# Causal attention: the fifth row tile's scores are placed 128 columns later in their PSUM banks

## The chip, the cores and the metric

The kernel runs on one core of a Trainium2 chip. The metric is the device time of one execution in microseconds (us); lower is better. The kernel before was timed three times: 2104.12, 2101.65 and 2104.04 us, median 2104.04 us. A fourth execution was recorded by the profiler; all rows below come from it.

## The reference

The program is a chain of residual blocks on an input of 4 sequences x 1024 tokens x 128 channels, in float32. Six blocks follow each other; the change touches the fifth only.

```python
x = x + 0.5 * _L0_ffn_ref(_layernorm(x), ...)
x = x + _L0_attn_ref(_layernorm(x), ...)        # convolution and a selective scan
x = x + 0.5 * _L0_ffn_ref(_layernorm(x), ...)
x = x + 0.5 * _L1_ffn_ref(_layernorm(x), ...)   # 8 experts, top 2
x = x + _L1_attn_ref(_layernorm(x), ...)        # the block of this case
x = x + 0.5 * _L1_ffn_ref(_layernorm(x), ...)   # 8 experts, top 2

def _L1_attn_ref(x, gamma, w_qkv, w_out):       # 8 heads of 128
    l2 = jnp.sqrt(jnp.sum(x * x, axis=-1, keepdims=True))
    xn = x / jnp.maximum(l2, 1e-12) * scale_norm * gamma
    qkv = jnp.einsum('bnc,fc->bnf', xn, w_qkv).reshape(b, n, 3, HEADS, DIM_HEAD)
    q, k, v = (qkv[:, :, 0], qkv[:, :, 1], qkv[:, :, 2])
    sim = jnp.einsum('bihd,bjhd->bhij', q * scale_attn, k)
    sim = jnp.where(causal_mask, neg, sim)      # key j > query i is masked
    attn = jax.nn.softmax(sim, axis=-1)
    out = jnp.einsum('bhij,bjhd->bihd', attn, v)
    return jnp.einsum('bnf,cf->bnc', out.reshape(b, n, DIM_INNER), w_out)
```

## The kernel before

The phases run one after the other, with a barrier of all engines between them: a first phase for the first three blocks, then routing, experts and combination of the fourth block, a normalisation, `attention_phase`, a second normalisation, and routing, experts and combination of the last block.

`attention_phase` folds the weights first, so that per head the scores are y times x transposed (y is the projected input, `attn_y`, x the normalised input, `attn_xk`) and the values are already multiplied by the output weights. A sequence has 1024 tokens, that is 8 row tiles of 128 queries. Row tile i (0 to 7) needs the keys up to its own, (i + 1) x 128 of them. A loop runs 16 times, over the pairs of heads of the 4 sequences; one turn G has 16 steps s, 8 row tiles for each of two heads. So every row tile index occurs 32 times. Two steps are taken ahead: step s issues the scores of step s + 2, and the first two scores of all are issued ahead of the loop.

What TensorE does in step s, in this order: `scores` of step s + 2, `turn` (transposes of the probabilities of step s), `values` of step s - 1, and in every second step a projection for what comes next (`project_y` into `attn_y`, or `project_v`). VectorE takes the maximum of the scores (L1983), the reciprocal of the row sum (L2014), the copies of the transposed probabilities out of PSUM (L2020), and adds the result to x (L1992). ScalarE takes the exponential (L1945), and copies projections out (L1930, L1936).

`scores` works like this. A matmul writes at most 512 float32 columns, one PSUM bank, so a row of scores is cut at 512. Each stretch is computed by three matmuls (a high and a low part of y and x in three combinations, `PASSES`), accumulated in PSUM. A stretch is at least 256 columns wide: where fewer are wanted, the matmul computes keys beyond the row's own and nobody reads them. The operands are of the type float32r. Then one matmul in bfloat16 adds the causal mask to the last 128 columns (L1844). The tile `ps_s` holds two rows of scores of two banks each; even row tiles use the first, odd ones the second.

```python
for lo in range(0, n, CH):                 # n = (i + 1) * 128, CH = 512
    hi = min(lo + CH, n)
    wide = max(hi, lo + 2 * P)
```

For the row tiles 0 to 7 this makes stretches of 256, 256, 384, 512, 512 + 256, 512 + 256, 512 + 384 and 512 + 512 columns. The row tile 4 wants 640 columns and computes 768.

The engines wait for each other through semaphores: `scores` waits until the exponential of the row tile two before it is done (`probs_ready`), the maximum waits for the mask's matmul (`scores_ready`), the exponential for the maximum (`max_ready`), `turn` for the exponential and for a free half of `ps_t` (`pT_copied`), `values` for the copy of the transposed probabilities.

Of the kernel before, what the change touches and what calls it, by code (L numbers as in the profile page):

```python
# [12 lines left out]
ALU = mybir.AluOpType  # L13
ACT = mybir.ActivationFunctionType
AX = mybir.AxisListType

P = 128
B, L, D = 4, 1024, 128
NT = B * L // P
TB = L // P  # L20
CH = 512
# [1673 lines left out]
def attention_phase(nc, g, A):  # L1695
# [19 lines left out]
    with Scope(nc, "attn") as s_:  # L1715
        xk = s_.sb("xk", [P, 2, 2, L], F32R)
# [4 lines left out]
        y = s_.sb("y", [P, 2, 2, L], F32R)  # L1721
        v = s_.sb("v", [P, 2, TB, 2 * D])
        probs = s_.sb("probs", [P, 2, L])
        pT = s_.sb("pT", [P, 2, L])
        neg_max = s_.sb("neg_max", [P, 2])
        row_sum = s_.sb("row_sum", [P, 4])
        inv_sum = s_.sb("inv_sum", [P, 2])
        ident16 = s_.sb("ident16", [P, P], BF16)
        causal = s_.sb("causal", [P, P], BF16)
        ps_s = s_.ps("ps_s", [P, 2, L])  # L1730
# [24 lines left out]
        added = s_.sem("added")  # L1755
        block = s_.block()

        def sequence(G):

            return 0 if isinstance(G, int) else (G // PAIRS) % B  # L1760
# [44 lines left out]
        def _(pe):  # L1805
            def project_y(G, c, head, slot):


                pe.wait_ge(m_staged, head + 1)
                b = sequence(G)  # L1810
                for k, (one, two) in enumerate(PASSES):
                    last = pe.matmul(ps_p[:, :], m[:, slot, one, :], xk[:, b % 2, two, c * CH:(c + 1) * CH],  # L1812
                                     start=(k == 0), stop=(k == 2))
                last.then_inc(y_ready, 1)
# [13 lines left out]
            def scores(G, s, head, slot):  # L1828

                i = s % TB  # L1830
                t = G * STEPS + s

                pe.wait_ge(y_lo, 2 * head + i // 4 + 1)
                pe.wait_ge(probs_ready, t + 1)
                b = sequence(G)
                n = (i + 1) * P
                for lo in range(0, n, CH):

                    hi = min(lo + CH, n)
                    wide = max(hi, lo + 2 * P)  # L1840
                    for k, (one, two) in enumerate(PASSES):
                        pe.matmul(ps_s[:, i % 2, lo:wide], y[:, slot, one, i * P:(i + 1) * P],  # L1842
                                  xk[:, b % 2, two, lo:wide], start=(k == 0), stop=(hi < n and k == 2))
                pe.matmul(ps_s[:, i % 2, i * P:n], ident16[:, :], causal[:, :], start=False, stop=True)\  # L1844
                    .then_inc(scores_ready, 1)

            def turn(G, s):
# [30 lines left out]
            for h in range(H):  # L1878
# [3 lines left out]
                          start=True, stop=True)  # L1882
                last = pe.matmul(ps_s[:, 1, (h // 4) * CH:(h // 4 + 1) * CH][:, at], g.w_qkv[:, 2, w], g.w_o[:, w],
                                 start=True, stop=True)
# [16 lines left out]
            for s in range(2):  # L1901
                scores(0, s, 0, 0)
# [22 lines left out]
        @block.scalar  # L1925
        def _(act):
            def take_y(c, head, slot):

                act.wait_ge(y_ready, 2 * head + c + 1 + 4)
                act.activation(y[:, slot, 0, c * CH:(c + 1) * CH], ps_p[:, :], ACT.Copy).then_inc(y_hi, 1)  # L1930

            def take_v(G, c):

                act.wait_ge(v_ready, V_CHUNKS * G + c + 1 + 1)
                act.sem_inc(waited, 1)
                act.activation(v[:, G % 2, 2 * c:2 * c + 2, :].rearrange("p t c -> p (t c)"), ps_p[:, :], ACT.Copy)\  # L1936
                    .then_inc(v_copied, 1)

            def exponentials(G, s):
                t = G * STEPS + s  # L1940
                i = s % TB

                act.wait_ge(max_ready, t + 1)
                n = (i + 1) * P
                act.activation(probs[:, s % 2, 0:n], ps_s[:, s % 2, 0:n], ACT.Exp, bias=neg_max[:, s % 2:s % 2 + 1],  # L1945
                               accum_out=row_sum[:, s % 4:s % 4 + 1]).then_inc(probs_ready, 1)


            act.sem_inc(probs_ready, 2)

            act.wait_ge(folded, 1)
            act.activation(m_all[:, 0, :], ps_s[:, 0, :], ACT.Copy, scale=DH ** -0.5).then_inc(fold_hi, 1)
            act.activation(n_all[:, 0, :], ps_s[:, 1, :], ACT.Copy).then_inc(fold_hi, 1)
            for c in range(2):
                take_y(c, 0, 0)
            for c in range(V_CHUNKS):
                take_v(0, c)
            for s in range(2):
                exponentials(0, s)
            with act.Fori(0, B * PAIRS) as G:  # L1960
                for s in range(STEPS):

                    act.wait_ge(turned, UNITS * G + upto[s])
                    exponentials(G + (s + 2) // STEPS, (s + 2) % STEPS)
                    if s in projections:
                        kind, ahead, c = projections[s]
                        if kind == "y":
                            take_y(c, 2 * G + ahead, ahead % 2)
                        else:
                            take_v(G + 1, c)  # L1970

        @block.vector
        def _(dve):
            def rest_of_y(c, head, slot):

                dve.wait_ge(y_hi, 2 * head + c + 1)
                dve.tensor_tensor(y[:, slot, 1, c * CH:(c + 1) * CH], ps_p[:, :],
                                  y[:, slot, 0, c * CH:(c + 1) * CH].bitcast(F32), ALU.subtract).then_inc(y_lo, 1)

            def maxima(G, s):  # L1980

                dve.wait_ge(scores_ready, G * STEPS + s + 1)
                dve.tensor_reduce(neg_max[:, s % 2:s % 2 + 1], ps_s[:, s % 2, 0:(s % TB + 1) * P], AX.X, ALU.max,  # L1983
                                  negate=True).then_inc(max_ready, 1)

            def add(G, s):
                t = G * STEPS + s

                dve.wait_ge(inv_ready, t + 1)
                dve.wait_ge(pv_ready, t + 3)  # L1990
                x = g.x[:, (G // PAIRS) * TB + s % TB, :]
                dve.scalar_tensor_tensor(out=x, in0=ps_o[:, 0:D], scalar=inv_sum[:, s % 2:s % 2 + 1], in1=x,  # L1992
                                         op0=ALU.mult, op1=ALU.add).then_inc(added, 1)


            dve.sem_inc(pT_copied, 2)
            dve.sem_inc(added, 2)

            for k, (to, scale) in enumerate(((m_all, DH ** -0.5), (n_all, 1.0))):
                dve.wait_ge(fold_hi, k + 1)  # L2000
                dve.scalar_tensor_tensor(out=to[:, 1, :], in0=ps_s[:, k, :], scalar=scale, in1=to[:, 0, :].bitcast(F32),
                                         op0=ALU.mult, op1=ALU.subtract).then_inc(fold_lo, 1)
            for c in range(2):
                rest_of_y(c, 0, 0)
            for s in range(2):
                maxima(0, s)
            with dve.Fori(0, B * PAIRS) as G:
                for s in range(STEPS):
                    t = G * STEPS + s
                    maxima(G + (s + 2) // STEPS, (s + 2) % STEPS)  # L2010

                    dve.wait_ge(probs_ready, t + 3)
                    dve.wait_ge(added, t + 1)
                    dve.reciprocal(inv_sum[:, s % 2:s % 2 + 1], row_sum[:, s % 4:s % 4 + 1]).then_inc(inv_ready, 1)  # L2014
                    for n, (lo, hi) in enumerate(parts[s]):
                        u = upto[s] - len(parts[s]) + n

                        dve.wait_ge(turned, UNITS * G + u + 1)
                        dve.wait_ge(pv_ready, t + 1)
                        dve.tensor_copy(pT[:, s % 2, lo * P:hi * P], ps_t[:, u % 2, 0:(hi - lo) * P])\  # L2020
                            .then_inc(pT_copied, 1)
                    if s > 0:
                        add(G, s - 1)
                    if s in projections and projections[s][0] == "y":
                        _, ahead, c = projections[s]
                        rest_of_y(c, 2 * G + ahead, ahead % 2)
                add(G, STEPS - 1)
# [6 lines left out]
def program(nc, A, out):  # L2034
    with ExitStack() as stack:
# [47 lines left out]
        moe_combine_phase(nc, g, "combine0")  # L2083
        layernorm_phase(nc, g, "ln4", rms_gamma=g.gamma[:, 0:1])
        attention_phase(nc, g, A)
        layernorm_phase(nc, g, "ln5", keep_tokens=True)
        moe_route_phase(nc, g, "route1")
# [59 lines left out]
```

## Time and profile before

| what | us |
|---|---|
| median of three timed runs | 2104.04 |
| profiled execution, its own time | 2100.87 |
| its span, first to last instruction | 2099.1 |
| TensorE matmul busy over the span | 1750.7 (83%) |
| VectorE busy over the span | 1355.3 (65%) |
| ScalarE busy over the span | 1022.4 (49%) |
| scores' matmuls of the attention (L1842), 1158 of them, busy | 268.0 |

A time in the tables is from the start of the span. A matmul's duration in the trace overlaps the next one's, since matmuls are pipelined; what one matmul costs a busy TensorE is the distance from its start to the start of the next. PE is TensorE's matmuls, PEld its weight loads (one ahead of every matmul), PEldq the short instructions of its queue that work out addresses or wait, DVE is VectorE, ACT is ScalarE.

### The profile page before, as it was taken

The page shows a single profiled execution, that of the slowest core. Times are in us where ns is not written, and L with a number is a line of the kernel's source. Part 1 is how long each engine was busy: PE and PEld are TensorE (multiplying, and loading weights), DVE is VectorE, ACT ScalarE, POOL GpSimd, SP SyncE. Part 2 cuts the span into 40 slices and gives each one's busy share as a digit, 9 for nine tenths or more (in the row PEclk, how much of TensorE's full clock was granted, in tenths as well). Part 3 has the DMA queues.
Part 4 walks back from the last instruction along what each step waited for, and adds up shares of the span by engine and source line. Part 5 has one row for each costly group of instructions (what it writes and reads, how often), then busy time and mean ns, then how long its engine had stood idle before and what let it go on. Part 6 is the DMA issues. An engine that isn't in the chain of part 4 may idle for free. (4 is left out here: it accounts for less than half of the span.)

```text
span 2099.1 us, 38888 instructions
## 1 busy us (share of the span) xinstructions
PE 1750.7 (83%) x11130; PEld 1416.6 (67%) x11131; DVE 1355.3 (65%) x2948; ACT 1022.4 (49%) x2217; POOL 804.3 (38%) x881
## 2 busy tenths in 40 slices
PE   6799989889888736888279999999999999639883
PEld 4555646546554435777168898998898898638772
DVE  3688788888888636333636767767767767573334
ACT  5967676676674413555133433433433433315551
POOL 0675775766657406777110010010001000047773
PEclk9879789799785656999579999999999999759997
DMA  2233333333333230112300000000000000101115
GB/s 77 91 108 105 103 103 105 108 98 114 101 101 119 72 136 25 48 49 48 83 1 1 0 0 0 0 0 0 0 0 0 0 0 0 40 10 49 48 49 136
DMA packets 83024, 111.69 MB, mean 53 GB/s; under 512 B 11546, under 2 KB 44766, under 8 KB 82432
## 3 DMA queue, kind: packets, MB, share of 16 engines
q1 hardware_dynamic: 72864, 91.39, 14.8%
q0 software_dynamic: 9216, 17.85, 3.2%
q10 hardware_dynamic: 864, 1.51, 0.2%
q8 instruction: 35, 0.57, 0.1%
q14 instruction: 45, 0.37, 0.1%
HBM read 95.76 MB, written 15.99 MB: 53 GB/s over the span
## 5 line engine op out<-in xcount | busy, mean ns | idle before, releaser
L1945 ACT ACTIVATE attn_probs<-attn_ps_s,attn_neg_max 128x128 f32<-128x128 f32 (+7 forms) x258 | 190.8, 740 | 368.9 <-DVE attn_neg_max L1983 283.3
L468 POOL TENSOR_TENSOR taps_in<-mac_state,mac_c_all 128x512 f32<-128x512 f32 x256 | 326.2, 1275 | 114.7 <-DVE mac_state L884 114.5
L1868 PE MATMUL attn_ps_o<-attn_v,attn_pT 128*128 x2304 | 303.4, 277 | 2.3 <-issue 1.4
L1868 PEld LDWEIGHTS attn_ps_o<-attn_v,attn_pT 128*128 128x128 f32 x2304 | 277.5, 192 | 7.8 <-issue 5.8
L1842 PE MATMUL attn_ps_s<-attn_xk,attn_y 128*128 (+1 forms) x1158 | 268.0, 358 | 1.1 <-ACT attn_probs L1945 1.1
L1983 DVE TENSOR_REDUCE attn_neg_max<-attn_ps_s 128x1 f32<-128x128 f32 (+7 forms) x258 | 194.2, 753 | 75.0 <-PE attn_ps_s L1844 73.4
L1792 POOL CAST attn_m<-attn_m_all 128x256 fp32r (+1 forms) x33 | 13.2, 401 | 546.6 <-PE attn_ps_p L1812 544.5
L1613 ACT ACTIVATE experts_hT<-experts_ps_h,experts_b 128x128 f32<-128x128 f32 x576 | 164.6, 369 | 104.1 <-PE experts_ps_h L1580 104.1
L646 ACT ACTIVATE mac_decay<-mac_delta,neg_a 128x512 f32<-128x512 f32 x256 | 175.8, 714 | 77.2 <-DVE mac_state L884 75.9
L1842 PEld LDWEIGHTS attn_ps_s<-attn_xk,attn_y 128*128 128x128 f32 x1158 | 195.3, 190 | 26.3 <-issue 1.3
L871 DVE TENSOR_TENSOR mac_bank<-mac_u,mac_bank 128x512 f32<-128x512 f32 x256 | 174.1, 680 | 54.5 <-PE mac_bank L1087 52.0
L1092 PE MATMUL mac_bank<-ident,taps_in 128*128 128x128 f32 x1024 | 201.0, 332 | 4.4 <-POOL taps_in L468 4.4
L2020 DVE COPY attn_pT<-attn_ps_t 128x512 f32<-128x512 f32 (+3 forms) x384 | 198.5, 545 | 2.7
L1087 PE MATMUL mac_bank<-mac_bc,mac_pick 64*128 64x512 f32 x256 | 154.4, 604 | 51.7 <-DVE mac_state L884 49.6
L1092 PEld LDWEIGHTS mac_bank<-ident,taps_in 128*128 128x128 f32 x1024 | 133.5, 165 | 77.1 <-issue 57.9
L884 DVE TENSOR_TENSOR_SCAN mac_state<-mac_decay,mac_carry,mac_bank 128x512 f32<-128x512 f32 x128 | 163.8, 1280 | 12.7 <-issue 1.3
L1552 POOL DMA_INDIRECT expert_rows<-experts_ys,target x144 | 151.6, 1053 | 50.1 <-issue 39.6
L1856 PE MATMUL attn_ps_t<-ident,attn_probs 128*128 128x128 f32 x1152 | 169.9, 275 | 0.0
L1590 PE MATMUL experts_ps_y<-w,experts_hT 128*128 x1152 | 165.1, 286 | 0.9 <-ACT experts_hT L1613 0.9
L1580 PE MATMUL experts_ps_h<-experts_xT,experts_w 128*128 128x128 f32 x1152 | 164.6, 287 | 0.1
L884 DVE TENSOR_TENSOR_SCAN mac_state<-mac_decay,mac_bank 128x512 f32<-128x512 f32 x128 | 156.2, 1221 | 12.2 <-issue 0.9
L1540 POOL DMA_INDIRECT experts_xs<-token_rows,source x144 | 140.8, 978 | 54.2 <-issue 37.5
(251 smaller groups left out, 2888.3 us busy)
## 6 DMA issues: line engine op xcount, KB each, us to landing
mac_c_all<-c_rows SPq DMA_DIRECT2D x256, 256.0 KB, 3.2
combine_rows<-expert_rows SPq DMA_DIRECT2D x32, 256.0 KB, 5.4
w<-in_w SPq DMA_DIRECT2D x2, 2048.0 KB, 10.0
experts_xs<-token_rows,source POOLq DMA_INDIRECT x144, 2.5
expert_rows<-experts_ys,target POOLq DMA_INDIRECT x144, 2.3
x<-in_hidden SPq DMA_DIRECT2D x8, 256.0 KB, 5.4
token_rows<-mac_stage SPq DMA_DIRECT2D x8, 256.0 KB, 3.8
token_rows<-ln_stage SPq DMA_DIRECT2D x8, 256.0 KB, 2.7
```

The lines of the kernel that those rows point to most:

```text
L468: pool.tensor_tensor(read[:, i % READS, :], state[:, i % STATES, :], c_all[:, i % CSLOTS, :], ALU.mult)\
L646: act.activation(decay[:, i % DECAYS, :], delta[:, q % 2, blk, :], ACT.Exp, scale=g.neg_a[:, blk, n:n + 1]).then_inc(decay_ready, 1)
L871: dve.tensor_tensor(bank[:, BANK_DRIVE + i % 2, :], u[:, q % 2, blk, :], bank[:, BANK_DRIVE + i % 2, :], ALU.mult).then_inc(driven, 1)
L884: dve.tensor_tensor_scan(state[:, i % STATES, :], decay[:, i % DECAYS, :], bank[:, BANK_DRIVE + i % 2, :], initial, ALU.mult, ALU.add).the ...
L1092: last = pe.matmul(bank[:, BANK_Y, j * P:(j + 1) * P], source[:, j * P:(j + 1) * P], ident[:, :], start=(first and j == 0), stop=final, is ...
L1590: last = pe.matmul(ps_y[:, m, 0:D], hT[:, m, c, :], g.w2[:, bass.ds(e * F + c * D, D)], start=(c == 0), stop=(c == FC - 1))
L1842: pe.matmul(ps_s[:, i % 2, lo:wide], y[:, slot, one, i * P:(i + 1) * P], xk[:, b % 2, two, lo:wide], start=(k == 0), stop=(hi < n and k == 2))
L1856: last = pe.transpose(ps_t[:, u % 2, (j - lo) * P:(j - lo + 1) * P], probs[:, s % 2, j * P:(j + 1) * P], g.ident[:, :])
L1868: last = pe.matmul(ps_o[:, 0:D], pT[:, s % 2, j * P:(j + 1) * P], v[:, G % 2, j, (s // TB) * D:(s // TB + 1) * D], start=(j == 0), stop=(j ...
L1945: act.activation(probs[:, s % 2, 0:n], ps_s[:, s % 2, 0:n], ACT.Exp, bias=neg_max[:, s % 2:s % 2 + 1], accum_out=row_sum[:, s % 4:s % 4 + ...
L1983: dve.tensor_reduce(neg_max[:, s % 2:s % 2 + 1], ps_s[:, s % 2, 0:(s % TB + 1) * P], AX.X, ALU.max, negate=True).then_inc(max_ready, 1)
L2020: dve.tensor_copy(pT[:, s % 2, lo * P:hi * P], ps_t[:, u % 2, 0:(hi - lo) * P])\
```

## The change

For row tile 4 alone a function `offset(i)` gives 128, for all others 0. The row's scores now lie in the columns 128 to 767 of its two banks, not 0 to 639. The first stretch is then 384 columns wide (bank columns 128 to 511, keys 0 to 383), the second 256 (bank columns 512 to 767, keys 384 to 639). The mask goes to the columns 640 to 767, and the maximum and the exponential read from column 128 on; they read 640 columns as before.

```diff
+        def offset(i):
+            return P if i == CH // P else 0
...
-                for lo in range(0, n, CH):
-
-                    hi = min(lo + CH, n)
-                    wide = max(hi, lo + 2 * P)
+                o = offset(i)
+                for lo in range(0, o + n, CH):
+
+                    hi = min(lo + CH, o + n)
+                    first = max(lo, o)
+                    wide = max(hi, first + 2 * P)
                     for k, (one, two) in enumerate(PASSES):
-                        pe.matmul(ps_s[:, i % 2, lo:wide], y[:, slot, one, i * P:(i + 1) * P],
-                                  xk[:, b % 2, two, lo:wide], start=(k == 0), stop=(hi < n and k == 2))
-                pe.matmul(ps_s[:, i % 2, i * P:n], ident16[:, :], causal[:, :], start=False, stop=True)\
+                        pe.matmul(ps_s[:, i % 2, first:wide], y[:, slot, one, i * P:(i + 1) * P],
+                                  xk[:, b % 2, two, first - o:wide - o], start=(k == 0),
+                                  stop=(hi < o + n and k == 2))
+                pe.matmul(ps_s[:, i % 2, o + i * P:o + n], ident16[:, :], causal[:, :], start=False, stop=True)\
                     .then_inc(scores_ready, 1)
...
-                act.activation(probs[:, s % 2, 0:n], ps_s[:, s % 2, 0:n], ACT.Exp, bias=neg_max[:, s % 2:s % 2 + 1],
+                o = offset(i)
+                act.activation(probs[:, s % 2, 0:n], ps_s[:, s % 2, o:o + n], ACT.Exp, bias=neg_max[:, s % 2:s % 2 + 1],
...
-                dve.tensor_reduce(neg_max[:, s % 2:s % 2 + 1], ps_s[:, s % 2, 0:(s % TB + 1) * P], AX.X, ALU.max,
+                dve.tensor_reduce(neg_max[:, s % 2:s % 2 + 1], ps_s[:, s % 2, offset(s % TB):offset(s % TB) + (s % TB + 1) * P], AX.X, ALU.max,
```

TensorE's order at steps 2 and 3 of the loop, first head of the pair, before: the scores of row tile 4 (the first four rows), its mask, transposes and values, then the scores of row tile 5. ISA rows are register instructions that work out an operand's address or a wait.

```order
L1842 MATMUL attn_ps_s<-attn_xk,attn_y 128x512 x3
L1842 ISA
L1842 MATMUL attn_ps_s<-attn_xk,attn_y 128x256
L1842 ISA
L1842 MATMUL attn_ps_s<-attn_xk,attn_y 128x256 x2
L1844 MATMUL attn_ps_s<-attn_causal,attn_ident 128x128
...
L1834 REGISTER_ALU
L1842 MATMUL attn_ps_s<-attn_xk,attn_y 128x512 x3
L1842 MATMUL attn_ps_s<-attn_xk,attn_y 128x256 x3
L1844 MATMUL attn_ps_s<-attn_causal,attn_ident 128x128
```

The same place in the changed kernel, where the line of the scores is L1847.

```order
L1847 MATMUL attn_ps_s<-attn_xk,attn_y 128x384 x3
L1847 ISA
L1847 MATMUL attn_ps_s<-attn_xk,attn_y 128x256
L1847 ISA
L1847 MATMUL attn_ps_s<-attn_xk,attn_y 128x256 x2
L1850 MATMUL attn_ps_s<-attn_causal,attn_ident 128x128
...
L1837 REGISTER_ALU
L1847 MATMUL attn_ps_s<-attn_xk,attn_y 128x512 x3
L1847 ISA
L1847 MATMUL attn_ps_s<-attn_xk,attn_y 128x256
L1847 ISA
L1847 MATMUL attn_ps_s<-attn_xk,attn_y 128x256 x2
L1850 MATMUL attn_ps_s<-attn_causal,attn_ident 128x128
```

Three matmuls are 384 columns wide in place of 512. Row tile 5, which shared the address of its second stretch with row tile 4, now works out its own, so two register instructions are added a loop turn. At the second head of the pair only the widths change; no instruction is added there. The other engines issue the same instructions in the same order.

## Rows read from the trace of the kernel before

**Rows 1.** Busy time of each engine in the attention's loop at full clock (--windows).

```profile
core 0: us, PE busy (x) PEld busy (x) DVE busy (x) ACT busy (x) POOL busy (x), PEclk, DMA share, GB/s
1083.50:1798.90 715.40, 713.11 (x5426) 645.98 (x5424) 503.72 (x1209) 282.93 (x637) 27.45 (x39) 1.00 0.00 0
```

**Rows 2.** Waits of TensorE in the same stretch (--waits, engine PE).

```profile
engine line waited for: us in total, times, longest us
PE attn_ps_o L1868 <- issue: 1.4, 8, 0.2
```

**Rows 3.** Timeline of TensorE, turn of the loop: row tiles 4 and 6 in full.

```profile
start us, us, engine line op out<-in xcount [idle before <-releaser]
1308.21 1.21 PE L1842 MATMUL attn_ps_s<-attn_xk,attn_y 128*128 x6
1309.27 0.23 PE L1844 MATMUL attn_ps_s<-attn_causal,attn_ident 128*128 128x128 bf16 x1
...
1313.05 1.39 PE L1842 MATMUL attn_ps_s<-attn_xk,attn_y 128*128 x6
1314.28 0.23 PE L1844 MATMUL attn_ps_s<-attn_causal,attn_ident 128*128 128x128 bf16 x1
```

**Rows 4.** The same timeline: row tile 0 (256 columns), row tile 2 (384).

```profile
1319.75 0.52 PE L1842 MATMUL attn_ps_s<-attn_xk,attn_y 128*128 x3
1320.11 0.23 PE L1844 MATMUL attn_ps_s<-attn_causal,attn_ident 128*128 128x128 bf16 x1
...
1325.88 0.69 PE L1842 MATMUL attn_ps_s<-attn_xk,attn_y 128*128 x3
1326.40 0.23 PE L1844 MATMUL attn_ps_s<-attn_causal,attn_ident 128*128 128x128 bf16 x1
```

**Rows 5.** Maxima of row tile 4, whole span (--lines by form, DVE).

```profile
L1983 DVE TENSOR_REDUCE attn_neg_max<-attn_ps_s 128x1 f32<-128x640 f32 x32 | 26.1, 814 | 0.0
```

**Rows 6.** TensorE's loads and register instructions at the scores' line (--source L1842).

```profile
engine op xcount: duration ns min/median/max, first and last start us, forms
L1842 PEld LDWEIGHTS attn_ps_s<-attn_xk,attn_y x1158: 187/188/353, 1075.8 to 1793.6; 128*128 128x128 f32 x193
L1842 PEldq FUSED_REGOPS  x64: 46/51/176, 1078.7 to 1756.6; - x64
```

**Rows 7.** Timeline of all engines around row tile 4 and the stall before it.

```profile
1305.68 0.23 PE L1844 MATMUL attn_ps_s<-attn_causal,attn_ident 128*128 128x128 bf16 x1
1305.95 0.56 DVE L1983 TENSOR_REDUCE attn_neg_max<-attn_ps_s 128x1 f32<-128x384 f32 x1 [0.18 <-PE attn_ps_s L1844]
1306.49 0.27 DVE L2020 COPY attn_pT<-attn_ps_t 128x128 f32<-128x128 f32 x1
1307.02 0.19 ACT L1945 ACTIVATION_READ_ACCUMULATOR attn_probs<-attn_ps_s,attn_neg_max 128x1 f32 x1
1307.19 0.48 PE L1868 MATMUL attn_ps_o<-attn_v,attn_pT 128*128 x2 [0.18 <-issue]
1309.04 0.69 DVE L1977 TENSOR_TENSOR attn_y<-attn_ps_p,attn_y 128x512 fp32r<-128x512 f32 x1 [0.72 <-ACT attn_y L1930]
1309.65 0.81 DVE L1983 TENSOR_REDUCE attn_neg_max<-attn_ps_s 128x1 f32<-128x640 f32 x1
1310.45 0.54 DVE L2020 COPY attn_pT<-attn_ps_t 128x384 f32<-128x384 f32 x1
1311.44 0.96 DVE L1983 TENSOR_REDUCE attn_neg_max<-attn_ps_s 128x1 f32<-128x768 f32 x1 [0.19 <-PE attn_ps_s L1844]
1311.68 0.83 PE L1868 MATMUL attn_ps_o<-attn_v,attn_pT 128*128 x6
```

**Rows 8.** Busy time behind the attention, cut where the granted clock changes (--windows).

```profile
1798.90:1813.80 14.90, 4.47 (x23) 4.09 (x21) 12.99 (x60) 5.64 (x12) 0.00 (x0) 0.66 0.22 63
1813.80:1820.70 6.90, 2.88 (x22) 2.15 (x20) 1.72 (x6) 4.22 (x9) 0.88 (x2) 0.99 0.57 169
1820.70:1880.80 60.10, 21.77 (x190) 20.33 (x190) 40.53 (x74) 6.10 (x7) 21.09 (x17) 0.50 0.01 3
1880.80:1885.50 4.70, 4.70 (x23) 4.70 (x23) 0.55 (x2) 2.35 (x9) 3.48 (x4) 0.50 0.22 56
1885.50:2069.80 184.30, 161.67 (x1202) 144.86 (x1200) 60.58 (x210) 98.84 (x351) 138.94 (x137) 1.00 0.18 47
```

## The prediction

> **What bounds the kernel now.** I read the table of busy times by stretch first, cut to the attention's loop. From 1083.5 to 1798.9 us, 715.40 us, TensorE's matmuls are busy for 713.11 us, VectorE for 503.72 and ScalarE for 282.93; the granted clock is 1.00 throughout, its upper level of 2.4 GHz [rows 1]. A busy matmul row alone proves little, since the durations overlap. So I read the waits of TensorE next: 1.4 us in all, 8 times, 0.2 us at the longest [rows 2]. Third, the distances between starts on the timeline, which are what a matmul really costs when nothing is idle. They are regular: the same widths have the same distances at different places [rows 3, 4]. So in this stretch TensorE's issue of matmuls sets the pace, and the other engines follow with idle time. Every column taken away from TensorE here should shorten the phase, as long as nobody else becomes late. A barrier ends the phase, and the phases behind it start that much earlier.
>
> **What a width costs.** From the first scores' matmul of row tile 4 to its mask's matmul is 1309.27 - 1308.21 = 1.06 us, for three matmuls of 512 and three of 256 columns [rows 3]. Row tile 0 has three of 256: 1320.11 - 1319.75 = 0.36 us. Row tile 2 has three of 384: 1326.40 - 1325.88 = 0.52 us [rows 4]. So three of 512 take 1.06 - 0.36 = 0.70 us, and three of 384 take 0.52. Row tile 6 gives a second price for 384: 1314.28 - 1313.05 = 1.23 us for 512 + 384, less 0.70, is 0.53 us [rows 3]. The change therefore removes 0.17 to 0.18 us per row tile 4 by these rows, each of which is rounded to 0.01. The other bound is the column rate: 3 x 128 columns at 2.4 GHz, the level that the rows grant here, are 0.16 us. I take 0.16, because a difference of three rounded differences can be off by 0.02, and the column rate fits the step from 256 to 384 as well (0.16 us by row tile 0 and row tile 2).
>
> **The sum.** Row tile 4 is met 32 times: the maxima of 640 columns are 32 [rows 5]. 32 x 0.16 = 5.1 us removed from TensorE (5.8 by 0.18). All lie in the loop; the first is issued at 1083.7, where the full clock begins, so none of them is at the lower level.
>
> **What is added.** Two register instructions a turn of the loop, for row tile 5 of the first head; 16 turns make 32. The same kind stands 64 times in the trace of before, at 51 ns median and 176 ns at most [rows 6]. They sit in TensorE's queue ahead of matmuls that are still waiting for the array. At row tile 4 two of them already lie between the wide and the narrow matmuls, and that group takes the 1.06 us which the parts without them add up to. I cost them at nothing; the busy matmuls in front hide them. If that cover failed, they would cost 32 x 51 ns = 1.6 us, and at the longest 32 x 176 ns = 5.6 us.
>
> **What only moves.** The maximum and the exponential read 640 columns as before, from another start; before, they crossed from one bank to the next after 512 columns, now after 384. I cost that at nothing. Even if they took longer, VectorE has 211 us to spare in the stretch. The mask's matmul is the same in another place. The second stretch stays 256 wide, and its matmuls now use all the columns that they compute. No DMA is in play: DMA share 0.00 [rows 1].
>
> **Who is late next.** With 0.16 us less, TensorE comes to everything behind row tile 4 earlier, by 0.16 us at first. The maximum of row tile 4 won't start earlier: VectorE is at the rest of y until it begins at 1309.65 [rows 7]. The nearest demand on it is the copy of the transposed probabilities, 1310.45 + 0.54 = 1310.99, which the values at 1311.68 need [rows 7]. They would start at 1311.52, still 0.53 us later. The transposes behind row tile 4 need the exponential that ended at 1307.21, 2 us ahead. The maximum of row tile 5 waited 0.19 us for its scores [rows 7], so VectorE has caught up there and also gains. The one regular stall, the 0.18 us ahead of the values at 1307.19, hangs on scores ended in the same step, then a maximum, then a copy that ended at 1306.76 [rows 7]. It starts from TensorE's own scores, so it moves with them and neither grows nor shrinks. I find no place where the 0.16 us is given back before the phase's end.
>
> **Behind the attention.** The clock is low for 4.70 us after the experts begin at 1880.8, and high for 6.90 us around 1817 in the normalisation [rows 8]. The changes of clock need not move by exactly what the work moves. If the rise in the experts comes 2 us earlier or later against the work, TensorE, which is fully busy there, gains or loses 1 us, since the lower clock does half the work. That is an error of about 1 us either way and no direction.
>
> **The Trainium skill, on the spacing.** By "TensorE: Matmul & The Clock Gate", section "Back-to-back issue gap", a sustained stream of weight loads and matmuls is spaced by both, about 81 ns at 128 columns and 131 ns at 512. By that slope 128 columns would be worth 17 ns and the change 96 x 17 ns = 1.6 us. The rows disagree: three of 512 take 0.70 us, 0.23 each [rows 3, 4]. The same section's formula for a single matmul's gap, columns divided by 2.4 plus 2.5 ns, gives 53 ns for the 128 columns and 5.1 us in all; the trace agrees with this one.
>
> **Rivals.**
> 1. *The weight load is the floor.* Each matmul loads 128 x 128 float32 weights for 188 ns [rows 6], longer than the 0.175 us that a matmul of 384 columns takes from start to start. If such a load could not be overlapped by another matmul's stream, a matmul of 384 would be spaced by 0.188 us and the gain per tile would be 0.70 - 0.56 = 0.14 us, 4.5 us in all, 2099.5; with the register instructions exposed too (1.6 us), 2101.1. For it: loads fill 645.98 of 715.40 us [rows 1]. Against it: matmuls of 256 stand 0.12 us apart with the same loads [rows 4], so loads do overlap.
> 2. *The time is hidden.* Some consumer gives it back, say a copy at a tight place that I haven't read: no change, 2104.0. For it: VectorE is busy 70% of the stretch and its work comes in bunches. Against it: TensorE's waits are 1.4 us in 715 [rows 2], and the nearest margin that I found is 0.53 us.
> 3. *Slower: the clock falls inside the attention.* TensorE now has less to do for each wait. If the stall at a turn's start, with fewer columns around it, let the clock drop to its lower level for a while, half of that while would be lost. The change only becomes a loss once the clock is low for over 10 us in this stretch (10 / 2 = 5). A fall for 20 us would give 2104.0 - 5.1 + 10 = 2108.9. For it: elsewhere the clock does fall between busy stretches [rows 8]. Against it: 715 us at 1.00 with the very same stalls [rows 1].
> 4. *The change isn't what it says.* It is: the order of instructions has 384 for 512 at both heads. No chance is kept for it.
>
> **How the numbers follow.** The sum is made against the profiled execution: 2100.87 - 5.1 = 2095.8 us of time, 2099.1 - 5.1 = 2094.0 us of span. That execution is 3.2 us under the median of the three runs, which themselves spread over 2.5 us. From the median: 2104.04 - 5.1 = 2098.9 us, 0.24% less. What a measurement of this kernel can tell from no change is about 0.2%, 4.2 us; the limit lies at 2099.8, close above my forecast. Chances: the forecast 0.73 (own range 2096.3 to 2101.0, from 5.8 us and the 1 us of the clock on one side, and a thinner gain with the clock against it on the other), rival 1 0.13, rival 2 0.10, rival 3 0.04. The range that holds 8 in 10 is 2095.8 to 2102.3; it leaves out rival 3 and most of rival 2. Over 0.2% faster are about 0.85 of my forecast's cases and a third of rival 1's, 0.66; over 0.2% slower is rival 3, 0.04; within 0.2% is the rest, 0.30.
>
> **What would show it.** In the profile after: the group of row tile 4 at 0.89 to 0.90 us from its first matmul to the mask for 1.06; row tile 5 unchanged at its start-to-start distances, though it now has register instructions (if not, the cost of these is seen there); a turn of the loop shorter by 0.32 us; TensorE's waits still around 1.4 us; the attention's loop shorter by 5.1 us; the maxima of 640 columns still at 814 ns, the clock at 1.00 in the stretch. I am wrong if the row tile's group shrinks and the loop does not (rival 2), if three of 384 take 0.56 us behind an empty wait (rival 1), or if the loop shrinks by 5 us and the whole does not, which would put the loss behind the attention.

## The result and the profile after

The changed kernel takes 2097.58 us (median of 20 runs, 2095.16 to 2101.36); the kernel before, in 20 runs that include the three known ahead, 2102.44 us (2097.39 to 2104.12). The ratio is 0.9981, 95% interval 0.9974 to 0.9987: 4.0 us less by the ratio, 4.9 us by the medians. The forecast was 5.1 us less. The measured gain is clear of zero, but by the ratio it is not larger than the 0.2% (4.2 us) that I had called the bound of "faster".

The profiled execution has a span of 2094.8 us against 2099.1. First the busy times by stretch of the changed kernel, in the loop at full clock, as in [rows 1]:

```profile
core 0: us, PE busy (x) PEld busy (x) DVE busy (x) ACT busy (x) POOL busy (x), PEclk, DMA share, GB/s
1082.40:1793.10 710.70, 708.08 (x5426) 645.09 (x5424) 503.30 (x1208) 282.98 (x636) 27.44 (x39) 1.00 0.00 0
```

The same 5426 matmuls take 708.08 us for 713.11. VectorE and ScalarE are as busy as before, and the clock stays at 1.00. Next TensorE's timeline at row tile 4 of the first head and the row tile behind it, to be held against [rows 3]:

```profile
start us, us, engine line op out<-in xcount [idle before <-releaser]
1305.69 1.04 PE L1847 MATMUL attn_ps_s<-attn_xk,attn_y 128*128 x6
1306.57 0.23 PE L1850 MATMUL attn_ps_s<-attn_causal,attn_ident 128*128 128x128 bf16 x1
1306.64 0.49 PE L1862 MATMUL attn_ps_t<-ident,attn_probs 128*128 128x128 f32 x3
1306.97 0.61 PE L1874 MATMUL attn_ps_o<-attn_v,attn_pT 128*128 x4
1307.34 1.30 PE L1847 MATMUL attn_ps_s<-attn_xk,attn_y 128*128 x6
1308.48 0.23 PE L1850 MATMUL attn_ps_s<-attn_causal,attn_ident 128*128 128x128 bf16 x1
```

From the first matmul to the mask it is 1306.57 - 1305.69 = 0.88 us, for 1.06 before. Over all 32 row tiles, by the start times in the trace, the mean is 0.895 us for 1.050: 0.155 us less each. Row tile 5, which now works out its own address, takes 1.14 us as before. The pace of the whole loop is read from the same mask of the first and of the last turn, 15 turns apart. Before:

```profile
1084.77 0.23 PE L1844 MATMUL attn_ps_s<-attn_causal,attn_ident 128*128 128x128 bf16 x1
1758.18 0.23 PE L1844 MATMUL attn_ps_s<-attn_causal,attn_ident 128*128 128x128 bf16 x1
```

After:

```profile
1083.45 0.23 PE L1850 MATMUL attn_ps_s<-attn_causal,attn_ident 128*128 128x128 bf16 x1
1752.55 0.23 PE L1850 MATMUL attn_ps_s<-attn_causal,attn_ident 128*128 128x128 bf16 x1
```

673.41 / 15 = 44.89 us a turn before, 669.10 / 15 = 44.61 us after: 0.29 us less, where two row tiles a turn promise 0.31. From the first scores' matmul to the phase's last matmul the loop with its two leading scores takes 718.34 us for 722.89, so 4.5 us less.

### The profile page after: what moved, and what is told of

Read it like the earlier page. It is cut to its first block and busy times, and to the rows that moved or that the text cites. A ratio compares the mean times of both kernels' runs of the same rounds, so it can differ in the third digit from the quotient of the medians.

```text
span 2094.8 us, 38920 instructions
## 1 busy us (share of the span) xinstructions
PE 1748.1 (83%) x11130; PEld 1417.5 (68%) x11131; DVE 1354.9 (65%) x2948; ACT 1022.5 (49%) x2217; POOL 804.0 (38%) x881
## 5 line engine op out<-in xcount | busy, mean ns | idle before, releaser
L1847 PE MATMUL attn_ps_s<-attn_xk,attn_y 128*128 (+1 forms) x1158 | 262.9, 354 | 1.1 <-ACT attn_probs L1952 1.1
L1847 PEld LDWEIGHTS attn_ps_s<-attn_xk,attn_y 128*128 128x128 f32 x1158 | 194.5, 191 | 22.3 <-issue 1.3
```

The costliest lines, as they stand in the source:

```text
L1847: pe.matmul(ps_s[:, i % 2, first:wide], y[:, slot, one, i * P:(i + 1) * P], xk[:, b % 2, two, first - o:wide - o], start=(k == 0), stop=(h ...
```

## Experiments

Below, "the loop" is that stretch from the first scores' matmul to the last matmul of the attention, from one profiled execution of each kernel; "a turn" is the mean distance of the mask of row tile 4 over 15 turns.

### 1. 128 columns less without moving anything

In the kernel before, the second stretch of row tile 4 isn't widened.

```diff
-                    wide = max(hi, lo + 2 * P)
+                    wide = max(hi, lo + 2 * P) if lo == 0 else hi
```

> The kernel before, but row tile 4's second stretch is computed 128 columns wide and not 256: 512 + 128 columns, 640 in all, the same number as in the changed kernel, without moving anything. Theory A (a matmul costs its columns at 2.4 GHz): three matmuls less 128 columns each, -0.16 us a tile, 32 tiles, -5 us: a ratio of 0.9976, as the changed kernel. Rival B (the weight load of 188 ns is the floor as soon as the matmul is narrow, or a float32r matmul under 256 columns runs at a lower rate): three of 128 take as long as three of 256 (0.36 us, ratio 1.000) or longer (up to four times a column's cost, 0.64 us for three: +0.28 us a tile, +9 us, ratio 1.004).

Measured: 2097.83 us, ratio 0.9985 (0.9976 to 0.9995). The group of row tile 4 is where the two theories part:

```profile
1304.00 1.12 PE L1842 MATMUL attn_ps_s<-attn_xk,attn_y 128*128 x6
1304.97 0.23 PE L1844 MATMUL attn_ps_s<-attn_causal,attn_ident 128*128 128x128 bf16 x1
```

0.97 us, between the 1.06 of before and the 0.88 of the change. The mean distances of the three narrow matmuls to the next start are 59, 111 and 116 ns, for 116, 120 and 123 at 256 columns. One of three comes near the column rate (128 columns at 2.4 GHz are 53 ns), the others stop at 111 ns or more. So 128 columns taken off a 256-column matmul are worth 0.07 us a tile, less than half of what they are worth off a 512-column matmul. A turn is 44.73 us, 0.16 us shorter; that is 2.6 us in 16 turns. Neither theory had the number: A's 0.16 us a tile is refuted for this width, and B's "no gain or a loss" too. The ratio alone doesn't show it, because its interval holds both -5 and -2.6 us. In this execution the clock had also risen earlier against the loop's start (from the first scores' matmul to the first mask of row tile 4 it is 7.06 us for 8.79), which makes the loop 4.2 us shorter in all; the turns are the cleaner reading.

### 2. The cut at another place: 256 + 384

```diff
-            return P if i == CH // P else 0
+            return 2 * P if i == CH // P else 0
```

> The changed kernel with row tile 4 another 128 columns later: 256 + 384 columns for 384 + 256. Theory A: same columns, same time as the changed kernel, -5 us against before (ratio 0.9976), 0.89 us from the first matmul to the mask. Rival (the cut between the banks or the order of wide and narrow matters, for TensorE, the maximum or the exponential): another group time by more than 0.02 us, or another duration of the 640-column maximum and exponential than 814 and 796 ns.

Measured: 2096.64 us, ratio 0.9981 (0.9971 to 0.9991); a turn 44.59 us; row tile 4:

```profile
1301.75 1.05 PE L1847 MATMUL attn_ps_s<-attn_xk,attn_y 128*128 x6
1302.64 0.23 PE L1850 MATMUL attn_ps_s<-attn_causal,attn_ident 128*128 128x128 bf16 x1
```

0.89 us. The maxima of 640 columns take 815 ns and the exponentials 796, as before. Where the banks' border lies in the row, and whether the narrow matmuls come first, made no difference here; the widths did.

### 3. The added register instructions taken away again

The second stretch of row tile 4 multiplies the keys from 512 on, whose address row tile 5 uses too.

```diff
+                    key = first if lo else first - o
...
-                                  xk[:, b % 2, two, first - o:wide - o], start=(k == 0),
+                                  xk[:, b % 2, two, key:key + wide - first], start=(k == 0),
```

> The changed kernel, but the second stretch of row tile 4 multiplies the keys 512 to 767 in place of 384 to 639 (so its scores are not the reference's). It shares the address with row tile 5 again, and the two register instructions that the change added a turn are gone; widths as in the changed kernel. Theory A: they were hidden, same time as the changed kernel within 0.3 us. Rival (exposed): 0.05 to 0.1 us a turn less, 0.8 to 1.6 us less than the changed kernel, seen at row tile 5 of the first head.

Measured: 2095.76 us, ratio 0.9977 (0.9967 to 0.9986). Register instructions at the scores' line, the changed kernel and then this one:

```profile
L1847 PEldq FUSED_REGOPS  x96: 46/46/176, 1077.5 to 1752.3; - x96
```

```profile
L1848 PEldq FUSED_REGOPS  x64: 46/51/176, 1076.4 to 1750.0; - x64
```

The 32 are gone. Row tile 5 of the first head takes 1.14 us in both, so where they stand they were hidden. The loop is 718.30 us for 718.34, but its start at the low clock was longer here (9.02 us from the first scores' matmul to the first mask of row tile 4, for 8.72). A turn is 44.58 us for 44.61 (44.60 in experiment 6), and that difference has a place, the one stall of a turn. TensorE's waits, first in the changed kernel and then in this one:

```profile
PE attn_ps_o L1874 <- issue: 2.6, 15, 0.2
```

```profile
PE attn_ps_o L1875 <- issue: 1.4, 8, 0.2
```

With the two instructions gone the view lists 8 stalls again, as in [rows 2]. The view leaves out the shorter ones: the stall is there in every turn. In the kernel before, two turns that follow each other have these rows, the copy that the values wait for and the values' first matmul:

```profile
1261.63 0.27 DVE L2020 COPY attn_pT<-attn_ps_t 128x128 f32<-128x128 f32 x1
1262.29 0.37 PE L1868 MATMUL attn_ps_o<-attn_v,attn_pT 128*128 x1
1306.49 0.27 DVE L2020 COPY attn_pT<-attn_ps_t 128x128 f32<-128x128 f32 x1
1307.19 0.37 PE L1868 MATMUL attn_ps_o<-attn_v,attn_pT 128*128 x1 [0.18 <-issue]
```

From the copy's end to the values it is 0.39 us in one and 0.43 us in the next; by the trace 0.383 and 0.429 us, in turn, with TensorE idle for 0.12 and 0.17 us. In between, TensorE's queue works through three short instructions (at L1865, L1866 and L1868), and the extra 0.046 us lies between the end of the first and the start of the second. In the changed kernel every turn is a long one:

```profile
1259.38 0.27 DVE L2027 COPY attn_pT<-attn_ps_t 128x128 f32<-128x128 f32 x1
1260.08 0.48 PE L1874 MATMUL attn_ps_o<-attn_v,attn_pT 128*128 x2 [0.18 <-issue]
1303.97 0.27 DVE L2027 COPY attn_pT<-attn_ps_t 128x128 f32<-128x128 f32 x1
1304.67 0.48 PE L1874 MATMUL attn_ps_o<-attn_v,attn_pT 128*128 x2 [0.17 <-issue]
```

The kernels with the added register instructions (changed, 2, 5, 6) have 15 long stalls and 2.6 to 2.7 us in the view, those without (before, 1, 3, 4, 7) have 7 or 8 and 1.2 to 1.4 us. From row tile 3's first matmul to row tile 4's, which holds the stall, it is 2.430 us in the mean of 15 turns with them (changed) and 2.413 without (this run; 2.412 before). So the two instructions cost about 0.02 us a turn, 0.3 us in the loop, and they cost it away from where they stand. Why the gap in the queue alternates, and why they end that, is not shown.

### 4. Columns added instead of removed

```diff
-                    wide = max(hi, lo + 2 * P)
+                    wide = lo + CH if i in (2, 6) else max(hi, lo + 2 * P)
```

> The kernel before with waste added: row tile 2 computes 512 columns for 384, row tile 6 512 + 512 for 512 + 384, the extra keys unread. Theory A (TensorE's columns set the pace in the loop, both ways): 2 x 3 x 128 columns more per head, 32 heads, 2 x 5.1 = +10.2 us, ratio 1.0049. Rival (part of TensorE's time in the loop is cover that another engine's waits make up for): less than that, +5 us or below, with fewer waits of TensorE.

Measured: 2111.08 us, ratio 1.0051 (1.0034 to 1.0068); the loop 733.16 us, 10.27 us longer; a turn 45.53 us, 0.64 us longer. By columns it is 64 tiles x 3 x 128 / 2.4 GHz = 10.2 us. Theory A holds within 0.1 us: no part of the added work falls into idle time.

### 5. The version that beats both: row tile 0 narrow as well

Experiment 1 says that even under 256 columns something is gained. The changed kernel, with 128 columns for row tile 0:

```diff
-                    wide = max(hi, first + 2 * P)
+                    wide = hi if i == 0 else max(hi, first + 2 * P)
```

> The changed kernel, and row tile 0 computes 128 columns for 256. Theory (the three narrow matmuls cost what they did behind the wide ones in the run with 512 + 128: 59, 112 and 117 ns, 0.29 us for 0.36): -0.07 us a tile, 32 tiles, -2.3 us beyond the changed kernel, ratio to before about 0.9966. Rival (the short first distance came from the wide matmul ahead, under whose stream the loads were got ready): 3 x 112 ns, -0.02 us a tile, -0.7 us beyond the changed kernel, not to be told from it.

Measured: 2094.46 us, ratio 0.9965 (0.9951 to 0.9978), beside the changed kernel's 0.9982 (0.9973 to 0.9992) in the same series. Row tile 0:

```profile
1317.14 0.44 PE L1847 MATMUL attn_ps_s<-attn_xk,attn_y 128*128 x3
1317.42 0.23 PE L1850 MATMUL attn_ps_s<-attn_causal,attn_ident 128*128 128x128 bf16 x1
```

0.28 us for the 0.36 of [rows 4], with mean distances of 62, 109 and 115 ns. The loop takes 715.58 us, 2.8 us less than in the changed kernel, 7.3 us less than before. The rival is refuted: the first short distance needs no wide matmul ahead of it, a projection's matmul of 256 columns (L1827) does as well. The two intervals overlap, so that this version is faster than the changed kernel rests on the loop and on the turn of 44.44 us for 44.60, not on the ratios.

### 6. The changed kernel again

> The changed kernel itself, for comparison on this chip: ratio 0.9976 to 0.9981, row tile 4 at 0.89 us, a turn of the loop at 44.60 us.

Measured: 2097.95 us, ratio 0.9982 (0.9973 to 0.9992), a turn 44.60 us, the loop 718.27 us, row tile 4 at 0.896 us in the mean.

### 7. What the 112 ns are: 192 columns

```diff
-                    wide = max(hi, lo + 2 * P)
+                    wide = lo + 192 if hi - lo == P else max(hi, lo + 2 * P)
```

> The kernel before, with 192 columns for 256 where 128 are wanted (row tile 0 and the second stretch of row tile 4). What sets the 112 ns of a 128-column matmul? Theory F, a floor of about 112 ns that doesn't depend on columns: 192 columns (80 ns at 2.4 GHz) take 112 ns too, three 0.31 to 0.34 us for 0.36, up to 64 x 0.05 = -3 us, ratio 0.9986 to 1.000. Theory R, a float32r matmul under 256 columns runs at half the column rate (128 columns 107 ns): 192 columns take 160 ns, three 0.48 us, 64 x 0.12 = +7.9 us, ratio 1.0037.

Measured: 2098.97 us, ratio 0.9991 (0.9982 to 1.0001); the loop 720.05 us. Row tile 0:

```profile
1317.50 0.47 PE L1842 MATMUL attn_ps_s<-attn_xk,attn_y 128*128 x3
1317.82 0.23 PE L1844 MATMUL attn_ps_s<-attn_causal,attn_ident 128*128 128x128 bf16 x1
```

0.32 us, with mean distances of 90, 109 and 116 ns, and 88, 112 and 117 in row tile 4. 192 columns and 128 columns stand equally far apart in the second and third matmul; the first follows its columns (80 ns at 2.4 GHz, 53 for 128). So for the second and third it is a floor that doesn't depend on the columns, as theory F says, and not a lower rate of float32r; for the first, theory F's 112 ns is refuted. The floor's source may be the weight load, which takes 188 ns each, one per matmul [rows 6], two of them overlapping. That was not isolated, since every matmul here loads its own weights; and the transposes (L1856), another kind of matmul of 128 columns, stand 109 ns apart as well, though their loads take 142 ns.

### 8 and 9. How far does TensorE's pace go?

Two passes of three, and one of three, in the changed kernel (the diff is that of two; with one it has `PASSES[:1]` and `k == 0`):

```diff
-                    for k, (one, two) in enumerate(PASSES):
+                    for k, (one, two) in enumerate(PASSES[:2]):
...
-                                  stop=(hi < o + n and k == 2))
+                                  stop=(hi < o + n and k == 1))
```

> The changed kernel with two of the three passes of the scores (the product of y's low part is left out, so the scores are less precise). It takes 4736 columns a head away from TensorE, 1.97 us, 32 heads, 63 us. Theory A (TensorE's columns set the pace, others have room): all of it, about 2033 us. Rival (room of the others ends soon): part of the 63 us comes back as waits of TensorE for copies of the transposed probabilities or for exponentials; 30 us or less would be gained if the room were as small as one row tile's 0.5 us margin at every step.

> The changed kernel with one of the three passes of the scores (scores of low precision). Another 63 us of columns less on TensorE than with two passes, where 40 of 63 us were gained. Theory A with its limit (above a certain pace copies and additions on VectorE are late): most of the second 63 us comes back as waits of TensorE for VectorE, less than 30 us are gained, a turn of the loop at 40.2 us or more. Rival (the 23 us lost with two passes were a local matter of one step): another 50 us or more, a turn of 39 us or less.

Measured: 2056.67 us and 2041.14 us, one run each. TensorE's waits with two passes, then with one:

```profile
engine line waited for: us in total, times, longest us
PE attn_ps_o L1874 <- DVE x L1999: 11.8, 32, 0.4
PE attn_ps_o L1874 <- DVE attn_pT L2027: 8.6, 15, 0.7
```

```profile
engine line waited for: us in total, times, longest us
PE attn_ps_o L1874 <- DVE x L1999: 36.5, 48, 1.0
PE attn_ps_t L1862 <- DVE attn_pT L2027: 19.6, 32, 0.6
PE attn_ps_o L1874 <- DVE attn_pT L2027: 14.0, 15, 1.1
...
```

With two passes the loop is 677.34 us, 41 us shorter of 63, and TensorE waits 20.4 us for VectorE: for additions to x and copies of transposed probabilities. With one pass it is 664.47 us, only 13 us shorter still, and the waits of the loop are 70 us. Theory A as written for experiment 8, all of the 63 us, is refuted; with its limit it stands in experiment 9. VectorE is busy 488 of 653 us there (75%) when it sets the pace: an engine can be the one that TensorE waits for while its average is far from 100%.

### 10. VectorE slowed in the changed kernel

```diff
+        spare = s_.sb("spare", [P, 2])
...
+                    dve.reciprocal(spare[:, s % 2:s % 2 + 1], row_sum[:, s % 4:s % 4 + 1])
                     dve.reciprocal(inv_sum[:, s % 2:s % 2 + 1], row_sum[:, s % 4:s % 4 + 1]).then_inc(inv_ready, 1)
```

> The changed kernel with VectorE given more to do: the reciprocal of each row sum is taken twice, the first into a tile that nobody reads; it lies ahead of the copies that TensorE needs. 256 of them at 152 ns, 39 us of busy time, some 0.07 to 0.15 us of delay each step. Theory A (TensorE sets the pace in the loop, and VectorE's margin at every step but one is larger than that): only the one stall at a turn's start grows, 16 x 0.07 to 0.15 = 1.1 to 2.4 us, a turn of 44.67 to 44.75 us for 44.60. Rival (the margin is used up, VectorE in truth sets the pace of the changed kernel): 18 to 39 us longer, a turn of 45.7 to 47 us.

Measured in one run: TensorE's wait is still the one at the turn's start:

```profile
engine line waited for: us in total, times, longest us
PE attn_ps_o L1875 <- issue: 3.5, 15, 0.2
```

The busy times of the loop, first in the changed kernel and then in this one:

```profile
1074.60:1793.20 718.60, 714.87 (x5450) 650.34 (x5449) 506.27 (x1217) 287.22 (x646) 27.44 (x39) 0.99 0.00 0
1071.80:1791.20 719.40, 714.76 (x5450) 650.61 (x5448) 519.54 (x1473) 287.23 (x646) 27.43 (x39) 0.99 0.00 0
```

VectorE is busy for 13.3 us more. The durations add up to 37 us more, near the 39 us that I had expected, but they overlap their neighbours', so VectorE was slowed by a third of what I had meant. A turn is 44.67 us for 44.61, the loop 719.26 us for 718.34: 0.9 us longer for 13 us more of VectorE's busy time, all of it at the step with the stall (2.490 us for 2.430). So at all the other steps VectorE has room for the delay of some 0.05 us (13.3 us over 256 steps), and the changed kernel is still paced by TensorE. A larger delay was not tried. And yet this execution took 2090.48 us, 7 us less than the changed kernel's median. None of it is in the loop, which brings us to the next table.

### Where the runs differ without a cause in the change

Each kernel's loop and the rest of its span, us, one profiled execution each:

| kernel | loop | rest of the span |
|---|---|---|
| before | 722.89 | 1376.3 |
| changed | 718.34 | 1376.5 |
| changed again (6) | 718.27 | 1379.5 |
| 512 + 128 (1) | 718.66 | 1376.2 |
| 256 + 384 (2) | 718.23 | 1372.5 |
| shared address (3) | 718.30 | 1374.2 |
| waste added (4) | 733.16 | 1375.4 |
| row tile 0 narrow (5) | 715.58 | 1377.5 |
| 192 columns (7) | 720.05 | 1375.3 |
| reciprocals twice (10) | 719.26 | 1369.5 |

The loop repeats to 0.1 us in the four executions with the same widths. The rest scatters over 10 us, though its code is the same in all. (Experiments 1 to 4 ran on one chip, 5 to 8 on a second, 9 and 10 on a third; what of the scatter belongs to the chip is not known.) The clock's part in it shows behind the attention. In the changed kernel, against [rows 8]:

```profile
1793.10:1809.40 16.30, 5.87 (x29) 5.28 (x28) 14.30 (x65) 7.05 (x15) 0.00 (x0) 0.58 0.28 83
1809.40:1812.80 3.40, 1.07 (x8) 0.59 (x6) 0.41 (x2) 1.90 (x4) 0.00 (x0) 1.00 0.75 223
1812.80:1874.30 61.50, 22.72 (x194) 21.60 (x194) 40.52 (x74) 6.72 (x6) 20.80 (x17) 0.50 0.01 2
1874.30:1881.10 6.80, 6.08 (x28) 5.79 (x29) 0.61 (x2) 3.01 (x11) 4.64 (x5) 0.50 0.22 57
```

The clock is high for 3.40 us in the normalisation where it was high for 6.90, so the router's matmuls behind it all run at the lower level and take 13.8 us for 13.0. When the experts begin, TensorE is busy for 6.08 us at the lower level, where it was for 4.70; at half the clock that is some 0.7 us more. From the end of the attention to the end of the span it is 301.7 us for 300.3, which is about what these two add up to. But the very same kernel, profiled again, took 302.2 us there, the kernel before is at the lower edge of the first nine in the table (300.3 to 302.2; with reciprocals twice it is 297.6), and so this is no effect of the change that the runs could show.

## Why the prediction was right, and where it was off

**TensorE sets the pace in the loop: shown.** Columns added cost their time (experiment 4), columns removed give it back (the change, 2, 5), and of 13 us more work on VectorE 0.9 us came through (10).

**0.16 us a tile, 32 tiles, 5.1 us: right in the tile, 0.6 us too much in the loop.** The tile lost 0.155 us in the mean, 4.96 us in 32. The loop lost 4.54. Of the 0.4 us between them about 0.3 us is the step with the stall: apart from row tile 4 it got longer by 0.018 us a turn (2.430 us for 2.412). The other 0.1 us is in the loop's first turn, 44.75 us for the later 44.60 (before, 44.93 for 44.89), where one step, row tile 3 of the second head, took 0.17 us more than in the other turns; no row shows why, and in experiment 6 that step is as long as in the other turns.

**"It neither grows nor shrinks", and register instructions at nothing: the two terms that I had wrong.** Experiment 3 puts them together. I had looked for the cost of the added instructions at row tile 5, and there it is nothing. They show at the stall, which TensorE's waits give as 2.6 us, 15 times, for the 1.4 us, 8 times, of [rows 2]; with the shorter ones counted it is 2.6 us for 2.3. My account of that stall stopped at the copy that ended at 1306.76. The values start 0.43 us after it, in the changed kernel as before, and those 0.43 us are TensorE's own queue: they follow a late copy (experiment 10), but their length is the queue's, 0.38 or 0.43 us turn about, and with the added instructions it was the longer one in every turn.

**Maximum and exponential over another border: shown.** The maxima of 640 columns still take 814 ns:

```profile
L1990 DVE TENSOR_REDUCE attn_neg_max<-attn_ps_s 128x1 f32<-128x640 f32 x32 | 26.0, 814 | 0.0
```

**Nobody late next: right for this size only.** The nearest copy, on VectorE in the same turn of the changed kernel:

```profile
1307.93 0.54 DVE L2027 COPY attn_pT<-attn_ps_t 128x384 f32<-128x384 f32 x1
1308.99 0.83 PE L1874 MATMUL attn_ps_o<-attn_v,attn_pT 128*128 x6
```

It ends at 1308.47, and the values that need it start at 1308.99: 0.52 us of margin, where I had worked out 0.53. The margins are used up somewhere between the 7 us of experiment 5 and the 63 us that experiment 8 took away.

**Rival 1, the weight load as the floor: refuted for 384 columns.** Three of 384 take 0.53 us behind an empty wait, not 0.56. A floor exists below that, at about 112 ns for 128 and 192 columns and not at the 188 ns of one load, since the loads overlap; at 256 columns (118 ns) one is just above it. That the load makes this floor is not shown. By the Trainium skill, "TensorE: Matmul & The Clock Gate", section "Back-to-back issue gap", the spacing of load and matmul pairs is set by both. At 128 columns the runs agree that columns alone don't set it, though their 112 ns are not the 81 ns of that section. At 384 and 512 columns they stand 177 and 230 ns apart, where the same section's formula for a single matmul's gap gives 163 and 216: 14 ns more each time, and the same difference of 53 ns.

**Rivals 2 and 3: not seen.** The loop kept 4.5 of 5.0 us, and the clock stayed at its upper level from its rise at the loop's start to the end.

**The time.** 2097.58 us lies 1.3 us under the forecast of 2098.9 and in the range. Part of this is the reference: the median of three that I started from, 2104.04, was 1.6 us above the median of 20, and from that one the same sum would have given 2097.3. The chance of 0.66 for "faster by over 0.2%" was too high for an effect of 0.22 to 0.24% of which the loop may give a little back: the measured ratio says 0.19%, with both sides of the bound in its interval.

## What to carry to other kernels

Where one engine issues without idle time, the start-to-start distance of its instructions is the price list, and a change is worth its count times the step in that list. Before narrowing a matmul ask from which width to which: from 512 to 384 the columns pay in full, from 256 to 128 a floor of about 112 ns leaves less than half, so 384 + 256 beats 512 + 128 at the same 640 columns. An instruction that is hidden where it stands can still cost something at the next stall of its queue, so compare the stalls of before and after one by one, also those that a list of waits leaves out. And judge a small change by the stretch that it touches, which here repeated to 0.1 us, when the rest of the program scatters by several.

## What the runs showed of the hardware that I had not expected

- Three float32r matmuls in a row, each with its own 128 x 128 weights, stand 59, 111 and 116 ns apart at 128 columns, 88, 112 and 117 at 192, and 116 to 123 at 256: the first follows its columns, the next two a floor.
- The same kernel's time outside the loop varied by 3 us between two profiled executions (1376.5 and 1379.5 us), and by 10 us over executions of code that is the same there. The length of the clock's short rise in the normalisation, 3.4 or 6.9 us, is part of that.
- TensorE's values start 0.383 or 0.429 us after the copy that they wait for, turn about, in the kernels without the two added register instructions, and always 0.429 us in those with them. The instructions stand elsewhere in the loop.
